# Attention product of an image kernel as three fp32r products of high and low parts, with two buffers for v

## The chip, the cores and the metric

The kernel runs on the 8 cores of one Trainium2 chip. Each core works on its own. Of each of the four images one core takes the upright copy and one the copy rotated by 180 degrees, and each gives one half of the output image. The metric is the device time of the slowest core in microseconds. A core has TensorE (PE, matmuls), VectorE (DVE), ScalarE (ACT), GpSimd (POOL) and SyncE (SP), which here only issues DMAs. The engines run their own queues in order and wait for each other by semaphores.

## The reference, cut to what matters

The first of two layers takes an image x of 192 channels and 128x128 pixels. The change is about these lines of it (b = 4, c = 192, 6 heads of 32 channels):

```python
qkv = conv2d(conv2d(x1, w_qkv), w_dw, padding=1, groups=3 * c)
q, k, v = jnp.split(qkv, 3, axis=1)
...
attn = jnp.einsum('bhcn,bhdn->bhcd', q, k) * temp
attn = conv2d(attn, w_head, padding=1)
attn = jax.nn.softmax(attn, axis=-1)
out = jnp.einsum('bhcd,bhdn->bhcn', attn, v).reshape(b, c, h, w)
out = conv2d(out, w_proj)
x2 = x1 + out
x3 = x2.reshape(b, c, hw).transpose(0, 2, 1)
y = layernorm(x3, g2, b2)
y = jax.nn.gelu(y @ w_fc1.T + b_fc1, approximate=False)
y = y @ w_fc2.T + b_fc2
y = jax.nn.gelu(y, approximate=False)
```

The attention is over channels, so attn is a small matrix per image, and the kernel folds it with w_proj into one 192x192 matrix, called mt. What remains per pixel is mt times v, and v is a depthwise 3x3 convolution.

## The kernel before

Five stages run one after the other with barriers between them: attention_statistics (a_ names), attention_and_mlp (b_), gate_and_scan_inputs (c_), selective_scans (d_), output_projection (e_). The change is in attention_and_mlp alone.

That stage walks down the image in 32 steps of 4 rows (512 pixels, a chunk), with 5 more to drain the pipeline. Each engine has a function `step(k)` that says in which order it works on the chunks that are in flight: step k begins chunk k, normalizes chunk k-1, does fc1 of k-2, fc2 of k-3 and the gate's taps of k-4. "Even" and "odd" below mean k.

The convolution that makes v works on pairs of chunks (pair m is chunks 2m and 2m+1). VectorE does it in 18 instructions of two kinds in turns: a "lo" one for channels 0 to 127 on 8 rows (128x1024) and a "hi" one for channels 128 to 191, with the two chunks of the pair stacked on 128 partitions (128x512). The first two read the input rows raw_lo and raw_hi into accumulators in PSUM, the next 14 add to these, and the last two write v_lo and v_hi to SBUF. Inputs and outputs have two buffers, taken in turns by m. `conv(m, lo, hi)` issues instructions lo to hi-1 of pair m. A step of VectorE is: copy the gate's taps of chunk k-5, subtract the mean (center, line 1003), 8 convolution instructions, add_x1 (line 1013: x2 = x1 + attention product, two instructions), normalize (line 1024), one more convolution instruction. Pair 0 is convolved in full before step 0. Of pair m (from 1 on) the first nine instructions are in step 2m-2 and the last nine in step 2m-1.

SyncE's queue goes by steps too. In step s it waits for add_x1 of chunk s and stores x2, loads x1 of chunk s+2, and where s is even issues the three DMAs of raw_lo and raw_hi of pair s/2 + 2 (`load_raw`). Behind these come the gate's taps of chunk s-5 and y of chunk s-3. Pairs 0 and 1 are loaded ahead of the steps.

TensorE's step is: mean of k-1, attend(k, 0), fc2 h=0 of k-3, fc1 t=0 and 1 of k-2, variance of k-1, attend(k, 1), fc2 h=1, fc1 t=2, the gate's product of k-4 (line 1213). attend(k, o) is half of the output channels of mt times v: an fp32 product with v_lo and one with v_hi. Each fp32 product stands in the trace as two MATMUL records. fc1 and fc2 already work with three fp32r products each, of high and low parts. The high part is a value rounded to fp32r, the low part the rest.

ScalarE's step is: squares of k-1, Gelu of y of k-3 (h=0), two Gelus each of hid t=0 and t=1 of k-2, a table load, Ln and Exp (the deviation of k-1), a table load, Gelu of y (h=1), hid t=2, and the rounding of xg of k-1. GpSimd's step is: sum of squares of k-1, hid's low part t=0 and 1 of k-2, sum of x2 of k, hid's low part t=2, xg's low part of k-1.

Of the kernel before, what the change touches and what calls it, by code (L numbers as in the profile page):

```python
# [16 lines left out]
ROWS = 4  # L17
# [696 lines left out]
def attention_and_mlp(nc, d):  # L714

    with ExitStack() as ctx:
# [94 lines left out]
        y_gelu = sem("y_gelu")  # L812
        taps_ready = sem("taps_ready")
        taps_copied = sem("taps_copied")

        loads = [(ln_gb, d["ln2_gb"]), (ln1_gb, d["ln1_gb"]), (w1, d["w1"]), (b1, d["b1"]), (w2, d["w2"]), (b2, d["b2"]), (wsa[:, :, 0:9], d["wsa"]), (wv, d["wv"])]
        x1v, x2v, yv = (d[k].rearrange("b (h p) n -> b p h n", h=2) for k in ("x1", "x2", "y"))
# [109 lines left out]
        def _(pool):  # L927
# [30 lines left out]
            def split_hid_low(k, t):  # L958

                pool.wait_ge(h_gelu, k.q * 3 + t + 1)  # L960
                if k.q >= 2:
                    pool.wait_ge(y_ready, k.q * 2 - 2)
                nc.gpsimd.tensor_tensor(hid_low[k.p][:, t], hid[k.p][:, t], hid_high[k.p][:, t].bitcast(FP32),  # L963
                                        ALU.subtract).then_inc(h_split, 1)

            def step(k):
                if k.back(1).is_real:
                    sum_squares(k.back(1))
                for t in range(2):
                    if k.back(2).is_real:  # L970
                        split_hid_low(k.back(2), t)
                if k.is_real:
                    sum_x2(k)
                if k.back(2).is_real:
                    split_hid_low(k.back(2), 2)
                if k.back(1).is_real:
                    split_xg_low(k.back(1))
# [4 lines left out]
        def _(dve):  # L982
# [43 lines left out]
            def conv(m, lo, hi):  # L1026

                if m >= CHUNKS // 2:
                    return
                for i in range(lo, hi):  # L1030
                    (dy, dx), t, high = TAPS[i // 2], i // 2, i % 2
                    raw, acc, v = ((raw_lo, acc_lo, v_lo), (raw_hi, acc_hi, v_hi))[high]
                    window = raw[m % 2][:, dy:dy + (ROWS if high else 2 * ROWS), dx:dx + WW]
                    w = wv[:, high, t:t + 1]
                    if m or t:
                        dve.wait_ge(conv_seq, m * VTAPS + i - 1)
                    if t == 0:
# [33 lines left out]
        def _(act):  # L1071
# [33 lines left out]
            def gelu_y(k, h):  # L1105
# [4 lines left out]
                act.wait_ge(y_ready, k.q * 2 + h + 1)  # L1110
                nc.scalar.activation(y[k.p][:, h], y_ps[h], ACT.Gelu, bias=b2[:, h:h + 1]).then_inc(y_gelu, 1)

            def step(k):
# [22 lines left out]
        def _(pe):  # L1136
# [40 lines left out]
            def attend(k, o):  # L1177

                m, g = divmod(k.q, 2)
                if o == 0:  # L1180
                    pe.wait_ge(mt_loaded, MT_DMAS * DMA)
                    pe.wait_ge(conv_seq, (m + 1) * VTAPS)
                    pe.wait_ge(x2_ready, k.q)
                to = slice(P * o, P * o + P)
                nc.tensor.matmul(o_ps[:, o], mt_lo[:, to], v_lo[m % 2][:, g * ROWS:(g + 1) * ROWS].rearrange("p r w -> p (r w)"),
                                 start=True, stop=False)
                last = nc.tensor.matmul(o_ps[:, o], mt_hi[g][:, to], v_hi[m % 2][:].rearrange("p r w -> p (r w)"),
                                        start=False, stop=True)
                if o == 1:
                    last.then_inc(o_ready, 1)  # L1190

# [1782 lines left out]
```

## Time and profile before

| | us |
|---|---|
| median of 3 runs | 3069.75 (3066.29 to 3075.84) |
| the profiled execution | 3066.23 |
| its span on the slowest core (core 6) | 3064.4 |
| spans of the other cores | 3045.8 to 3063.2 |
| the stage of the change in that span | about 599 to 1120 |
| TensorE busy in the whole span | 2504.0 |
| VectorE | 2571.7 |
| ScalarE | 2359.7 |
| GpSimd | 2217.6 |

All eight cores have a mean granted TensorE clock of 0.913 to 0.920. The rows further down are of core 6. Times in them are us from the start of the span. A timeline row has the start, the duration, the engine, the line of the kernel, the operation with output and inputs, and in brackets how long the engine was idle before it and what ended that. Two rows in a row of one engine can overlap by some hundredths, since instructions are pipelined. Shares over the whole span mix five stages with different limits, so the stage is read from windows inside it.

### The profile page before, as it was taken

The page shows a single profiled execution, that of the slowest core. Times are in us where ns is not written, and L with a number is a line of the kernel's source. Part 1 is how long each engine was busy: PE and PEld are TensorE (multiplying, and loading weights), DVE is VectorE, ACT ScalarE, POOL GpSimd, SP SyncE. Part 2 cuts the span into 40 slices and gives each one's busy share as a digit, 9 for nine tenths or more (in the row PEclk, how much of TensorE's full clock was granted, in tenths as well). Part 3 has the DMA queues.
Part 4 walks back from the last instruction along what each step waited for, and adds up shares of the span by engine and source line. Part 5 has one row for each costly group of instructions (what it writes and reads, how often), then busy time and mean ns, then how long its engine had stood idle before and what let it go on. Part 6 is the DMA issues. An engine that isn't in the chain of part 4 may idle for free. (4 is left out here: it accounts for less than half of the span.)

```text
span 3064.4 us, 32149 instructions; the slowest of 8 cores (3045.8 to 3064.4 us)
## 1 busy us (share of the span) xinstructions
PE 2504.0 (82%) x7841; PEld 1148.0 (37%) x7876; DVE 2571.7 (84%) x2731; ACT 2359.7 (77%) x3304; POOL 2217.6 (72%) x1536
## 2 busy tenths in 40 slices
PE   6999998389999968998876887777788777777868
PEld 3454444245555532322212222333123444444322
DVE  5899998688888715988876999999799899999968
ACT  5999998257777746886666888888688899999833
POOL 5899998345556535777645776898669999999953
PEclk9999999589999978997767999999899988999979
DMA  3222221244444324663335540002721344342258
GB/s 106 68 78 78 73 78 52 66 103 108 121 115 129 89 68 123 180 171 112 108 104 97 81 62 25 14 15 35 203 62 48 83 89 84 91 90 64 73 130 215
DMA packets 205895, 282.84 MB, mean 92 GB/s; under 512 B 46784, under 2 KB 94848, under 8 KB 203440
## 3 DMA queue, kind: packets, MB, share of 16 engines
q1 hardware_dynamic: 205712, 280.78, 36.6%
q8 instruction: 68, 1.11, 0.2%
q14 instruction: 115, 0.94, 0.1%
HBM read 173.89 MB, written 106.82 MB: 92 GB/s over the span
## 5 line engine op out<-in xcount | busy, mean ns | idle before, releaser
L2247 POOL TENSOR_TENSOR d_hc<-d_h,d_hc 128x512 f32<-128x512 f32 (+2 forms) x384 | 624.7, 1630 | 140.2 <-DVE d_h L2310 101.2
L2310 DVE TENSOR_TENSOR_SCAN d_h<-d_da,d_h,d_b_ps 128x512 f32<-128x512 f32 x495 | 611.3, 1267 | 13.0 <-issue 6.2
L2523 PE MATMUL d_y_ps<-d_hc,d_ident 128*128 128x256 f32 (+1 forms) x1280 | 488.3, 507 | 74.7 <-POOL d_hc L2247 73.0
L2378 ACT ACTIVATE d_da<-d_dt,d_zero,d_a 128x512 f32<-128x512 f32 x512 | 382.4, 804 | 0.4
L302 POOL TENSOR_TENSOR a_qk<-a_qk,a_prod 128x512 f32<-128x512 f32 x264 | 336.4, 1274 | 51.3 <-ACT a_prod L533 32.3
L2292 DVE TENSOR_TENSOR d_b_ps<-d_b_ps,d_du 128x1024 f32<-128x1024 f32 (+1 forms) x272 | 311.7, 1146 | 29.0 <-POOL d_du L2222 17.7
L2523 PEld LDWEIGHTS d_y_ps<-d_hc,d_ident 128*128 128x128 f32 x1280 | 242.1, 204 | 230.1 <-issue 129.6
L352 DVE SCALAR_TENSOR_TENSOR a_acc_ps<-a_raw,a_wdw,a_acc_ps 128x512 f32<-128x512 f32 x462 | 309.6, 746 | 0.0
L647 PE MATMUL a_qkv_ps<-a_x,a_wqkv 96*128 96x512 f32 (+1 forms) x640 | 307.5, 605 | 0.1
L2389 ACT COPY d_hc<-d_c_ps 128x512 f32<-128x512 f32 (+2 forms) x320 | 239.5, 748 | 78.6 <-PE d_c_ps L2483 76.9
L2222 POOL TENSOR_TENSOR d_du<-d_dt,d_u 128x512 f32<-128x512 f32 x176 | 248.7, 1413 | 57.9 <-ACT d_dt L2368 36.8
L2469 PE MATMUL d_raw_ps<-d_dts,d_w_dt 128*64 128x512 f32 (+1 forms) x480 | 204.5, 656 | 67.3 <-ACT d_dt L2368 47.4
L2310 DVE TENSOR_TENSOR_SCAN d_h<-d_b_ps,d_h,d_bt 128x512 f32<-128x512 f32 x185 | 227.6, 1264 | 35.5 <-issue 34.5
L2228 POOL TENSOR_TENSOR d_bt<-d_bt,d_du 128x1024 f32<-128x1024 f32 (+1 forms) x112 | 228.9, 2044 | 16.2 <-DMA d_bt<-bc 0.3
L2483 PE MATMUL d_c_ps<-d_bcs,d_sel 128*64 128x256 bf16 (+3 forms) x768 | 158.1, 320 | 100.8 <-ACT d_hc L2389 100.3
L963 POOL TENSOR_TENSOR b_hid_low<-b_hid,b_hid_high 128x512 fp32r<-128x512 f32 x96 | 122.1, 1272 | 152.2 <-ACT b_hid L1082 148.4
L2483 PE MATMUL d_b_ps<-d_bcs,d_sel 128*64 128x512 bf16 (+1 forms) x733 | 162.4, 393 | 69.1 <-DVE d_h L2310 65.4
L1783 PE MATMUL c_xz_ps<-c_xg,c_w_in 96*128 96x512 f32 (+2 forms) x384 | 215.5, 703 | 0.0
L533 ACT ACTIVATE a_prod<-a_raw,a_consts,a_wdw 128x512 f32<-128x512 f32 x264 | 210.6, 813 | 5.1 <-ACTq L497 0.5
L2368 ACT ACTIVATE d_dt<-d_raw_ps,d_dt_bias 128x512 f32<-128x512 f32 x176 | 120.9, 687 | 82.0 <-PE d_raw_ps L2469 80.8
L2483 PEld LDWEIGHTS d_c_ps<-d_bcs,d_sel 128*64 128x64 bf16 (+1 forms) x768 | 61.8, 105 | 240.2 <-ACT d_hc L2389 150.6
L647 PEld LDWEIGHTS a_qkv_ps<-a_x,a_wqkv 96*128 96x128 f32 (+1 forms) x640 | 109.1, 183 | 104.7 <-issue 104.7
(256 smaller groups left out, 5609.0 us busy)
## 6 DMA issues: line engine op xcount, KB each, us to landing
d_bt<-dts_turned SPq DMA_DIRECT2D x64, 512.0 KB, 5.1
a_x_in<-in_x SPq DMA_DIRECT2D x32, 384.0 KB, 3.9
x<-a_x SPq DMA_DIRECT2D x32, 384.0 KB, 3.0
v<-a_v_raw SPq DMA_DIRECT2D x32, 384.0 KB, 4.5
b_x<-x SPq DMA_DIRECT2D x32, 384.0 KB, 5.4
x<-b_x SPq DMA_DIRECT2D x32, 384.0 KB, 3.6
y<-b_y SPq DMA_DIRECT2D x32, 384.0 KB, 3.6
c_y<-y SPq DMA_DIRECT2D x32, 384.0 KB
```

The source lines that it names most:

```text
L302: ins = nc.gpsimd.tensor_tensor(qk[k.p][:, 0], qk[k.p][:, 0], prod[(k.c * PTAPS + t - 1) % PRODS][:], ALU.add)
L352: ins = nc.vector.scalar_tensor_tensor(qk[k.p][:, src] if t == 8 else acc_ps[n][:], window, w, acc_ps[n][:], ALU.mult, ALU.add)
L647: last = nc.tensor.matmul(qkv_ps[n % 2][0:cut.stop - cut.start], wqkv[:, h, cut], x1[k.p][:, h], start=(h == 0), stop=(h == 1))
L2222: nc.gpsimd.tensor_tensor(x.shaped(du[x.p][:]), x.shaped(dt[x.n % DT_DEPTH][:]), x.of_u(u), ALU.mult).then_inc(du_ready, 1)
L2228: nc.gpsimd.tensor_tensor(bt_of(x), bt_of(x), du[x.p][:].unsqueeze(1).broadcast_to([LANES, x.by_pool, UNIT]), ALU.mult).then_inc(bt_ready, 1)
L2247: nc.gpsimd.tensor_tensor(c, states, c, ALU.mult).then_inc(hc_ready, 1)
L2292: nc.vector.tensor_tensor(b_ps[:, n], b_ps[:, n], du[x.p][:].unsqueeze(1).broadcast_to([LANES, states, UNIT]), ALU.mult).then_inc(dbu_read ...
L2310: nc.vector.tensor_tensor_scan(x.run(h[x.p][:, n]), x.run(da_of(x, n)), x.run(bt_of(x)[:, n - x.by_dve] if by_pool else b_ps[:, n]), initi ...
L2378: nc.scalar.activation(da_of(x, n), dt[x.n % DT_DEPTH][:], ACT.Exp, scale=a[:, x.tile, o:o + 1], bias=zero[:, 0:1]).then_inc(da_ready, 1)
L2389: nc.scalar.copy(hc_of(x)[on, 2 * q:2 * q + 2], c_of(x, q)[on]).then_inc(cs_ready, 1)
L2483: return nc.tensor.matmul(out[lanes], pick.broadcast_to([LANES, lanes.stop - lanes.start]), moving, start=True, stop=True)
L2523: last = nc.tensor.matmul(out, ident[:], hc_of(x)[:, state], start=(state == 0 and not (x.o and x.columns)), stop=(state == STATES - 1))
```

## The change

The attention product uses three fp32r products instead of one fp32 product: high part of mt times high part of v, high times low, low times high. For each half o of the output and each of v_lo and v_hi that is three matmuls of 512 columns where there was one fp32 matmul.

- mt is rounded once by ScalarE (`round_mt`) and its low part formed once by GpSimd (`split_mt_low`), ahead of the steps.
- v_lo and v_hi each get two buffers for a high and two for a low part. ScalarE rounds pair m in step 2m-1 behind the squares (`round_v`). GpSimd subtracts in the same step: v_hi's low part behind the sum of squares, v_lo's behind the sum of x2.
- So that v is finished by then, the convolution is moved one step earlier: the first nine instructions of pair m are now in step 2m-3 and the last nine in step 2m-2. Those of pair 1 that would be in step -1 stand ahead of step 0.
- TensorE's attend waits for v_split (both subtractions of the pair) instead of the convolution. VectorE's last two instructions of a pair wait for v_split of the pair two before instead of o_ready.
- SyncE's queue is as it was.

```diff
+            def split_v_lo(m):
+
+                pool.wait_ge(v_rounded, 2 * m + 2)
+                if m >= 2:
+                    pool.wait_ge(o_ready, 2 * m - 2)
+                nc.gpsimd.tensor_tensor(v_lo_low[m % 2][:], v_lo[m % 2][:], v_lo_high[m % 2][:].bitcast(FP32),
+                                        ALU.subtract).then_inc(v_split, 1)
...
+            def split_mt_low():
+                pool.wait_ge(mt_rounded, 1)
+                for i, mt in enumerate((mt_lo, mt_hi[0], mt_hi[1])):
+                    last = nc.gpsimd.tensor_tensor(mt_parts[1][i][:], mt[:], mt_parts[0][i][:].bitcast(FP32), ALU.subtract)
+                last.then_inc(mt_split, 1)
...
             def step(k):
+                if k.is_first:
+                    split_v_lo(0)
+                    split_v_hi(0)
+                    split_mt_low()
                 if k.back(1).is_real:
                     sum_squares(k.back(1))
+                ahead = k.q // 2 + 1
+                splits_v = k.q % 2 and ahead < CHUNKS // 2
+                if splits_v:
+                    split_v_hi(ahead)
                 for t in range(2):
                     if k.back(2).is_real:
                         split_hid_low(k.back(2), t)
                 if k.is_real:
                     sum_x2(k)
+                if splits_v:
+                    split_v_lo(ahead)
                 if k.back(2).is_real:
                     split_hid_low(k.back(2), 2)
...
                         if t == 8 and m >= 2:
-                            dve.wait_ge(o_ready, 2 * m - 2)
+                            dve.wait_ge(v_split, 2 * m - 2)
...
             def step(k):
-                ahead, half = k.q // 2 + 1, k.q % 2 * (VTAPS // 2)
+                ahead, half = (k.q + 1) // 2 + 1, (k.q + 1) % 2 * (VTAPS // 2)
                 if k.is_first:
                     conv(0, 0, VTAPS)
+                    conv(1, 0, VTAPS // 2)
...
+            def round_v(m):
+
+                act.wait_ge(conv_seq, (m + 1) * VTAPS)
+                if m >= 2:
+                    act.wait_ge(o_ready, 2 * m - 2)
+                nc.scalar.copy(v_hi_high[m % 2][:], v_hi[m % 2][:]).then_inc(v_rounded, 1)
+                nc.scalar.copy(v_lo_high[m % 2][:], v_lo[m % 2][:]).then_inc(v_rounded, 1)
...
             def step(k):
                 late, old, now = k.back(3), k.back(2), k.back(1)
+                if k.is_first:
+                    round_v(0)
+                    round_mt()
                 if now.is_real:
                     square(now)
+                if k.q % 2 and k.q // 2 + 1 < CHUNKS // 2:
+                    round_v(k.q // 2 + 1)
...
                 if o == 0:
-                    pe.wait_ge(mt_loaded, MT_DMAS * DMA)
-                    pe.wait_ge(conv_seq, (m + 1) * VTAPS)
+                    pe.wait_ge(mt_split, 1)
+                    pe.wait_ge(v_split, 2 * m + 2)
                     pe.wait_ge(x2_ready, k.q)
                 to = slice(P * o, P * o + P)
-                nc.tensor.matmul(o_ps[:, o], mt_lo[:, to], v_lo[m % 2][:, g * ROWS:(g + 1) * ROWS].rearrange("p r w -> p (r w)"),
-                                 start=True, stop=False)
-                last = nc.tensor.matmul(o_ps[:, o], mt_hi[g][:, to], v_hi[m % 2][:].rearrange("p r w -> p (r w)"),
-                                        start=False, stop=True)
+                rows = slice(g * ROWS, (g + 1) * ROWS)
+                for n, (w, lo, hi) in enumerate(((0, v_lo_high, v_hi_high), (0, v_lo_low, v_hi_low), (1, v_lo_high, v_hi_high))):
+                    nc.tensor.matmul(o_ps[:, o], mt_parts[w][0][:, to], lo[m % 2][:, rows].rearrange("p r w -> p (r w)"),
+                                     start=(n == 0), stop=False)
+                    last = nc.tensor.matmul(o_ps[:, o], mt_parts[w][1 + g][:, to], hi[m % 2][:].rearrange("p r w -> p (r w)"),
+                                            start=False, stop=(n == 2))
```

Three places of the order show what moved. The first is VectorE around step 5. b_x20 and b_x21 are the two buffers of x2, so b_x20 is written by add_x1 of an even chunk, and raw_lo1 and raw_lo0 are the input rows of pairs 3 and 4. In the kernel before, the end of step 5 (from add_x1 of chunk 5 on) and the start of step 6:

```order
L1013 SCALAR_TENSOR_TENSOR b_x21<-b_x11,b_ln1_gb,b_o_ps 96x512 x2
L1024 TENSOR_TENSOR b_xg0<-b_xn0,b_stat_ps 96x1024
L1043 SCALAR_TENSOR_TENSOR b_v_hi1<-b_raw_hi1,b_wv,b_acc_hi 128x512
L1051 COPY b_taps1<-b_mlp_ps1 64x512
L1003 TENSOR_TENSOR b_xn1<-b_x21,b_stat_ps 96x1024
L1039 TENSOR_SCALAR b_acc_lo<-b_raw_lo0,b_wv 128x1024
L1039 TENSOR_SCALAR b_acc_hi<-b_raw_hi0,b_wv 128x512
```

In the changed kernel, the start of step 5:

```order
L1090 COPY b_taps0<-b_mlp_ps1 64x512
L1042 TENSOR_TENSOR b_xn0<-b_x20,b_stat_ps 96x1024
L1078 TENSOR_SCALAR b_acc_lo<-b_raw_lo0,b_wv 128x1024
L1078 TENSOR_SCALAR b_acc_hi<-b_raw_hi0,b_wv 128x512
L1082 SCALAR_TENSOR_TENSOR b_acc_lo<-b_raw_lo0,b_wv,b_acc_lo 128x1024
```

The first instruction on raw_lo0 (pair 4) stood behind the centering of chunk 5 (b_xn1) and stands now behind that of chunk 4 (b_xn0), one step earlier.

The DMAs of these rows in SyncE's queue of the changed kernel, step 4 (the same in both kernels but for the line numbers):

```order
L882 DMA x2<-b_x20 96x2x512
L865 DMA b_x10<-x1 96x2x512
L872 DMA b_raw_lo0<-v 128x10x128
L876 DMA b_raw_hi0<-v 64x6x128 x2
L887 DMA y<-b_y1 96x2x512
```

The loads of pair 4 are still issued behind the store of x2 of chunk 4.

The third place is GpSimd in an odd step of the steady state, in the changed kernel:

```order
L986 TENSOR_TENSOR b_v_hi_low<-b_v_hi,b_v_hi_high 128x512
L970 TENSOR_TENSOR b_hid_low<-b_hid,b_hid_high 128x512 x2
L955 TENSOR_TENSOR b_x_sum<-b_x 96x512
L978 TENSOR_TENSOR b_v_lo_low<-b_v_lo,b_v_lo_high 128x1024
L970 TENSOR_TENSOR b_hid_low<-b_hid,b_hid_high 128x512
L962 TENSOR_TENSOR b_xg_low<-b_xg,b_xg_high 96x1024
L950 TENSOR_TENSOR b_sq_sum<-b_sq 96x512
```

The two subtractions of v are new; between the sum of x2 and the low part of hid (t=2) there was nothing before.

## Rows read from the trace of the kernel before

**Rows 1.** Windows, one step long: stretch, its length, busy us (instructions) of PE, PEld, DVE, ACT, POOL, granted clock, DMA share, GB/s.
```profile
733.47:748.30 14.83, 14.74 (x54) 8.31 (x53) 13.12 (x16) 11.09 (x15) 8.69 (x6) 1.00 0.59 140
```

**Rows 2.** Timeline of TensorE over one step of the steady state.
```profile
731.03 0.39 PE L1162 MATMUL b_mlp_ps<-b_xg_high,b_w_high 96*128 96x512 f32 x1
...
733.83 1.02 PE L1175 MATMUL b_stat_ps<-b_sq_sum,b_mean_w 96*96 96x512 f32 x2
734.68 1.02 PE L1185 MATMUL b_o_ps<-b_v_lo,b_mt_lo 128*96 128x512 f32 x2
735.54 1.02 PE L1187 MATMUL b_o_ps<-b_v_hi,b_mt_hi 128*96 128x512 f32 x2
...
738.47 0.40 PE L1162 MATMUL b_mlp_ps<-b_xg_high,b_w_high 96*128 96x512 f32 x1
...
740.12 1.05 PE L1213 MATMUL b_mlp_ps<-b_y,b_wsa 96*32 96x512 f32 x4
741.10 1.10 PE L1170 MATMUL b_stat_ps<-b_x_sum,b_mean_w 96*96 96x512 f32 x2
...
743.99 0.40 PE L1202 MATMUL b_mlp_ps<-b_hid_low,b_w_high 128*96 128x512 f32 x1
```

**Rows 3.** Timeline of ScalarE in the same step.
```profile
731.31 0.69 ACT L1111 ACTIVATE b_y<-b_mlp_ps,b_b 96x512 f32<-96x512 f32 x1 [1.59 <-PE b_mlp_ps L1202]
...
739.38 0.68 ACT L1111 ACTIVATE b_y<-b_mlp_ps,b_b 96x512 f32<-96x512 f32 x1
...
741.28 1.04 ACT L1103 CAST b_xg_high<-b_xg 96x1024 fp32r<-96x1024 f32 x1
```

**Rows 4.** Timeline of VectorE around the first tap of a pair.
```profile
721.83 1.40 DVE L1013 SCALAR_TENSOR_TENSOR b_x<-b_x,b_ln_gb,b_o_ps 96x512 f32<-96x512 f32 x2 [0.62 <-issue]
...
728.55 1.28 DVE L1039 TENSOR_SCALAR b_acc_lo<-b_raw_lo,b_wv 128x1024 f32<-128x1024 f32 x1
...
735.28 0.74 DVE L1043 SCALAR_TENSOR_TENSOR b_acc_hi<-b_raw_hi,b_wv,b_acc_hi 128x512 f32<-128x512 f32 x1
736.66 1.40 DVE L1013 SCALAR_TENSOR_TENSOR b_x<-b_x,b_ln_gb,b_o_ps 96x512 f32<-96x512 f32 x2 [0.63 <-issue]
```

**Rows 5.** Timeline of GpSimd in the same step.
```profile
738.14 1.29 POOL L948 TENSOR_TENSOR b_x_sum<-b_x 96x512 f32<-96x512 f32 x1 [1.45 <-DVE b_x L1013]
...
742.70 2.39 POOL L955 TENSOR_TENSOR b_xg_low<-b_xg,b_xg_high 96x1024 fp32r<-96x1024 f32 x1
```

**Rows 6.** Timeline of SyncE's queue in the same (even) step, issues only.
```profile
738.09 0.31 SPq L875 DMA_DIRECT2D x<-b_x  x1
...
738.93 0.80 SPq L865 DMA_DIRECT2D b_raw_lo<-v  x1
739.77 1.68 SPq L869 DMA_DIRECT2D b_raw_hi<-v  x2
```

**Rows 7.** The tile raw_hi, all 32 loads: time from issue to landing.
```profile
DMA to landing us min/median/max: 5.8/7.8/9.8
```

**Rows 8.** Timeline of TensorE after idle gaps, in the lead-in and in the drain.
```profile
638.59 2.02 PE L1170 MATMUL b_stat_ps<-b_x_sum,b_mean_w 96*96 96x512 f32 x2 [4.81 <-POOL b_x_sum L948]
...
644.24 0.52 PE L1162 MATMUL b_mlp_ps<-b_xg_low,b_w_high 96*128 96x512 f32 x1
...
1095.35 1.05 PE L1213 MATMUL b_mlp_ps<-b_y,b_wsa 96*32 96x512 f32 x4 [1.79 <-ACT b_y L1111]
1097.84 0.47 PE L1202 MATMUL b_mlp_ps<-b_hid_high,b_w_high 128*96 128x512 f32 x1 [1.44 <-POOL b_hid_low L963]
...
1098.70 0.63 PE L1202 MATMUL b_mlp_ps<-b_hid_high,b_w_high 128*96 128x512 f32 x1
...
1101.26 0.63 PE L1162 MATMUL b_mlp_ps<-b_xg_high,b_w_high 96*128 96x512 f32 x1
```

**Rows 9.** Timeline of VectorE: add_x1 of chunks 0, 1 and 31.
```profile
623.33 1.40 DVE L1013 SCALAR_TENSOR_TENSOR b_x<-b_x,b_ln_gb,b_o_ps 96x512 f32<-96x512 f32 x2
...
635.80 1.40 DVE L1013 SCALAR_TENSOR_TENSOR b_x<-b_x,b_ln_gb,b_o_ps 96x512 f32<-96x512 f32 x2
...
1077.66 1.40 DVE L1013 SCALAR_TENSOR_TENSOR b_x<-b_x,b_ln_gb,b_o_ps 96x512 f32<-96x512 f32 x2 [8.03 <-PE b_o_ps L1187]
```

**Rows 10.** The tile raw_lo, instruction group of line 1043: ns min/median/max, first and last start.
```profile
L1043 DVE SCALAR_TENSOR_TENSOR b_acc_lo<-b_raw_lo,b_wv,b_acc_lo x112: 1274/1278/1282, 601.1 to 1044.2; 128x1024 f32<-128x1024 f32 x112
```

More of the change, by code:

```diff
@@ L754, in attention_and_mlp @@
         raw_hi = [sb(f"raw_hi{p}", [2 * HI, ROWS + 2, WW + 2]) for p in range(2)]
+        mt_parts = [[sb(f"mt_{part}{i}", [LO, C], FP32R) for i in range(3)] for part in ("high", "low")]
         v_lo = [sb(f"v_lo{p}", [LO, 2 * ROWS, WW]) for p in range(2)]
         v_hi = [sb(f"v_hi{p}", [2 * HI, ROWS, WW]) for p in range(2)]
+        v_lo_high, v_lo_low = ([sb(f"v_lo_{part}{p}", [LO, 2 * ROWS, WW], FP32R) for p in range(2)] for part in ("high", "low"))
+        v_hi_high, v_hi_low = ([sb(f"v_hi_{part}{p}", [2 * HI, ROWS, WW], FP32R) for p in range(2)] for part in ("high", "low"))
         x2 = [sb(f"x2{p}", [P, 2, NPX]) for p in range(2)]
@@ L814, in attention_and_mlp @@
         taps_copied = sem("taps_copied")
+        mt_rounded = sem("mt_rounded")
+        mt_split = sem("mt_split")
+        v_rounded = sem("v_rounded")
+        v_split = sem("v_split")
         loads = [(ln_gb, d["ln2_gb"]), (ln1_gb, d["ln1_gb"]), (w1, d["w1"]), (b1, d["b1"]), (w2, d["w2"]), (b2, d["b2"]), (wsa[:, :, 0:9], d["wsa"]), (wv, d["wv"])]
@@ L964, in split_hid_low, with split_v_hi @@
                                         ALU.subtract).then_inc(h_split, 1)
+            def split_v_lo(m):
[4 more added lines that the diff above has]
+                                        ALU.subtract).then_inc(v_split, 1)
+            def split_v_hi(m):
+                pool.wait_ge(v_rounded, 2 * m + 1)
+                if m >= 2:
+                    pool.wait_ge(o_ready, 2 * m - 2)
+                nc.gpsimd.tensor_tensor(v_hi_low[m % 2][:], v_hi[m % 2][:], v_hi_high[m % 2][:].bitcast(FP32),
+                                        ALU.subtract).then_inc(v_split, 1)
+            def split_mt_low():
[3 more added lines that the diff above has]
+                last.then_inc(mt_split, 1)
             def step(k):
+                if k.is_first:
+                    split_v_lo(0)
+                    split_v_hi(0)
+                    split_mt_low()
                 if k.back(1).is_real:
                     sum_squares(k.back(1))
+                ahead = k.q // 2 + 1
+                splits_v = k.q % 2 and ahead < CHUNKS // 2
+                if splits_v:
+                    split_v_hi(ahead)
                 for t in range(2):
@@ L1111, in gelu_y, with round_mt @@
                 nc.scalar.activation(y[k.p][:, h], y_ps[h], ACT.Gelu, bias=b2[:, h:h + 1]).then_inc(y_gelu, 1)
+            def round_v(m):
+                act.wait_ge(conv_seq, (m + 1) * VTAPS)
+                if m >= 2:
+                    act.wait_ge(o_ready, 2 * m - 2)
+                nc.scalar.copy(v_hi_high[m % 2][:], v_hi[m % 2][:]).then_inc(v_rounded, 1)
+                nc.scalar.copy(v_lo_high[m % 2][:], v_lo[m % 2][:]).then_inc(v_rounded, 1)
+            def round_mt():
+                act.wait_ge(mt_loaded, MT_DMAS * DMA)
+                for i, mt in enumerate((mt_lo, mt_hi[0], mt_hi[1])):
+                    last = nc.scalar.copy(mt_parts[0][i][:], mt[:])
+                last.then_inc(mt_rounded, 1)
             def step(k):
                 late, old, now = k.back(3), k.back(2), k.back(1)
+                if k.is_first:
+                    round_v(0)
+                    round_mt()
                 if now.is_real:
                     square(now)
+                if k.q % 2 and k.q // 2 + 1 < CHUNKS // 2:
+                    round_v(k.q // 2 + 1)
                 if late.is_real:
```

## The prediction

> **What bounds the kernel now.** I read the busy shares by windows first, then the timelines of one step on each engine, then SyncE's queue. The change touches only the second of five stages (attention product and MLP, about 599 to 1120 us of the trace), and the barriers on both sides of it keep the other stages as they are. In its steady state the stage takes 14.83 us for one step of 4 image rows. A window of just that length has 14.74 us of TensorE, 13.1 of VectorE, 11.1 of ScalarE and 8.7 of GpSimd, at full granted clock [rows 1]. So TensorE looks like the bound. The timeline shows that it is so only in one half of a step. From the end of fc1's second block (733.83) the gate product starts 6.29 us later, at 740.12 [rows 2], and it starts right behind the Gelu of y at 739.38 [rows 3]: ScalarE's run of two Gelus, a table load, Ln, Exp, a table load and one Gelu of y ends last there. TensorE's own work in that stretch (variance, attend o=1, fc2, fc1) ends about 0.26 us earlier. In the other half (gate product, mean, attend o=0, fc2, two fc1 blocks) TensorE alone sets the pace. VectorE follows: its eight convolution taps take 7.4 us (728.55 to 735.94), and add_x1 comes after them, 8.11 us after the first tap [rows 4].
>
> **The matmuls.** An fp32 product of 512 columns takes 0.86 us (734.68 to 735.54), and six fp32r ones take 1.40 (731.03 to 733.83 holds twelve) [rows 2]. Each half of attend goes from 2 x 0.86 = 1.72 to 6 x 0.233 = 1.40 us, which saves 0.32. For o=0 that is on the path. For o=1 it only makes TensorE wait 0.32 longer for ScalarE. So all else equal a step would take 14.51 instead of 14.83, and 29 full-pace steps give back 9.3 us, not the 18.6 that the matmuls save.
>
> **The splits.** ScalarE's two roundings cost about 1.04 for 1024 columns and 0.6 for 512, in every second step. They stand where ScalarE waits 1.59 us for fc2 [rows 3], so they cost nothing there; without that cover they would cost up to 1.7 us in each pair. GpSimd's subtractions are bounded by its 2.39 us for 96x1024 and 1.29 for 96x512 [rows 5]. The one for v_hi fits in a gap. The one for v_lo comes directly behind x2's sum and must end before the next step's attend. At the old pace mean and attend came late enough for that; I come back to it.
>
> **The shift of the convolution** decides. The change starts every convolution one step earlier, but leaves the loads of its input where they were. Before, the tap that needs the load for pair m ran in step 2m-2; now it runs in step 2m-3. SyncE issues that load in its step 2m-4, behind the store of x2, which waits for add_x1 of that same step. So now only the mean and the centering lie between add_x1 and the first tap. In the trace a first tap could start 5.3 us after x2 is ready (721.83 + 1.40 to 728.55) [rows 4]. The load is not there by then: x2 is ready at 738.06, the store goes out at 738.09, raw_lo at 738.93, and the two raw_hi issues from 739.77 to 741.45, the second one starting about 740.8 [rows 6]; raw_hi lands 7.8 us (5.8 to 9.8) after its issue [rows 7]. The last one lands about 3.0 + 7.8 = 10.8 us after x2 is ready. VectorE stands still for some 5.5 us in steps 1, 3, ..., 27, which is 14 times, and add_x1 of that step is queued behind the eight taps.
>
> An odd step, from add_x1 to add_x1: 1.40 + 10.8 + 0.1 for the wake-up + 7.4 = 19.7 us. Everything else in it is done by then, also TensorE, which runs out of work about 3 us before the next sum.
>
> The even step behind it starts with all engines waiting for add_x1, so now the new subtraction is on the path. Counted from add_x1: x2's sum starts at 1.48 (736.66 to 738.14) and takes 1.25, then v_lo 2.39 as for 96x1024 [rows 4, 5]: 5.1. I take that row because column counts agree; a subtraction of 128x1024 at twice the 512-column price would be 2.6. Attend o=0 from 5.2 to 6.6; fc2 2.07 (738.47 - 735.54 - 0.86) to 8.65; two fc1 blocks 2.80, held 0.1 by the low part of xg, to 11.55; variance 0.85 to 12.4; attend o=1 to 13.8; 0.25 until add_x1 starts: 14.05 [rows 2]. VectorE's own run would be ready at 12.8. A pair thus takes 19.7 + 14.05 = 33.75 us against 29.66.
>
> **TensorE's clock.** In each pair TensorE is idle for about 3 us, does the mean (0.9), and is idle again for 1.4, until v_lo is split. The lead-in shows what follows such gaps: after 4.81 us idle, mean, attend and the first fc1 product up to the second one's start take 5.65 us (638.59 to 644.24) where the warm engine takes 2.89 for mean, attend and first fc2 (741.10 to 743.99), 2.8 more; in the drain, after idle gaps of 1.79 and 1.44, the fp32r products come 0.43 apart (1098.70 to 1101.26) instead of 0.23, for eight of them, 1.6 more [rows 2, 8]. 
>
> **The lead-in.** The first half of the second convolution is now ahead of the first add_x1: 7.4 + 1.2 = 8.6 us, so add_x1 of step 0 moves from 623.33 [rows 9] to 631.9. The roundings, splits and cold attend that follow the first convolution's end at 616 add up to about 12.5 us and hide under the 16 us of taps. Step 1 has a late load too: add_x1 of step 1 comes 19.7 later, at 651.6 (before 635.80).
>
> **The sum.** From add_x1 of step 1 to that of step 31: 14 even steps (2 to 28) x 14.05 = 196.7, 13 odd steps (3 to 27) x 19.7 = 256.1, and 3 steps without convolution x 14.5 = 43.5, together 496.3. It ends at 1147.9 where it was 1077.66 [rows 9], 70.2 later. The clock adds 14 x 2.0 = 28. The drain stays. The profiled execution took 3066.2 (span 3064.4), so 3066.2 + 98.2 = 3164.4. That execution is 0.1% under the median of the runs, so I say 3165.
>
> **Rivals.** (1) The clock does not fall, or only where no work waits: 3066.2 + 70 = 3136. For it: the mean breaks the gap; against it: the drain shows a fall with shorter gaps. 0.17. (2) The load hides. It would have to land within 5.3 us of x2's store instead of 10.8, and then the planned gain is left: 3066.2 + 8.6 - 9.3 = 3065.5, and, should ScalarE's half give way too, 3066.2 + 8.6 - 18.6 = 3056. That is the side of "not slower". Nothing in the trace speaks for it: the shortest landing of raw_hi is 5.8 after an issue that itself comes 2.7 after x2. 0.04. (3) The loads land in 6 us, since the queue is emptier after a stall: 14 x 1.8 us less, and 3140 with the clock term, 3112 without. 0.04. (4) Contention: VectorE and GpSimd get in each other's way with the added 2.39 + 1.29 us of GpSimd in a pair. If VectorE lost all of that, 15 x 3.7 = 55 us more, 3220. Against it: all 112 inner taps of raw_lo take 1.274 to 1.282 us, whatever GpSimd does beside them [rows 10]. 0.03. The Trainium skill (SBUF — State Buffer, Who interferes with whom) says that the two exclude each other when a VectorE instruction has two SBUF inputs and GpSimd reads SBUF; a wide reading of it would give this rival, but the taps have one input in SBUF and the accumulator in PSUM.
>
> **Chances and range.** Forecast as summed: 0.72. Its own range: landing between 10.4 and 11.2 after x2 (14 x 0.4 = 6 us either way), the clock between 1.6 and 2.8 (-6, +11), v_lo at 2.6 (+3), and the scatter of the runs, 3 below to 6 above the median: 3150 to 3190. With rival 1 the range is 3130 to 3192. A measurement of this kernel can tell 0.3%, about 9 us, from no change. Slower by more: 0.96; within: 0.03; faster: 0.01 (both out of rival 2).
>
> **What would show it.** In the profile after: VectorE's first tap (line 1078) waiting some 5 us for the DMA of raw_lo or raw_hi, 14 times; add_x1 starting 19.7 and about 16 us apart in turns; TensorE's first attend product of every even step waiting for v_lo_low; granted clock under 1 in the stage, where it was 1.00; add_x1 of step 0 about 8.6 us later. The prediction is wrong if the first taps don't wait, and too high by up to 28 us if the clock stays at 1.00.

## The result and the profile after

The changed kernel takes 3153.35 us and the kernel before 3072.8 in the same comparison (medians of four executions each). Here and in all that follows the executions in the chip's slower state are left out, one of each here, and the rest has medians of 3152.64 (3152.11 to 3154.05) and 3069.75, 82.9 us apart: a ratio of 1.0275 [1.0251, 1.0299]. A ratio in this text can differ by 0.1% from the quotient of the two medians beside it. The forecast of 3165 was 12 us too high.

The profiled execution took 3154.05 us with a span of 3152.0 on core 2 (the other cores 3137.3 to 3151.7). All rows of after are of core 2. The first part of its page, busy time of each engine in the whole span:

```profile
PE 2543.0 (81%) x8004; PEld 1190.9 (38%) x8004; DVE 2569.7 (82%) x2731; ACT 2380.2 (76%) x3339; POOL 2276.1 (72%) x1571
```

VectorE has as much work as before (2571.7), TensorE 39 us more (part of its work is at the lower clock), and the span has grown by 87.6. So most of the time is in waits. Measured from the first instruction of attention_and_mlp to the first of the next stage, that stage takes 548.4 us before (median of the cores, 545.9 to 550.2) and 631.6 after (629.2 to 642.8). The other stages are the same within the scatter of the cores. All of the loss is where the change is.

The list of waits of after, from 650 to 1160 us: engine, line, what it waits for, us in total, times, the longest:

```profile
DVE b_acc_lo L1078 <- DMA b_raw_hi<-v: 63.0, 13, 6.4
...
PE b_stat_ps L1229 <- POOL b_x_sum L955: 47.7, 15, 8.3
...
PE b_o_ps L1246 <- issue: 7.4, 14, 1.3
```

The first row is new: the first tap of a pair waits for its input, 4.8 us each time (with the one of step 1 it is 14 times, 68.0 us). Before, that tap never waited [rows 4]. VectorE over one odd step, from add_x1 to add_x1:

```profile
801.62 1.40 DVE L1052 SCALAR_TENSOR_TENSOR b_x<-b_x,b_ln_gb,b_o_ps 96x512 f32<-96x512 f32 x2 [1.89 <-issue]
...
813.87 1.29 DVE L1078 TENSOR_SCALAR b_acc_lo<-b_raw_lo,b_wv 128x1024 f32<-128x1024 f32 x1 [5.12 <-DMA b_raw_hi<-v]
...
821.26 1.39 DVE L1052 SCALAR_TENSOR_TENSOR b_x<-b_x,b_ln_gb,b_o_ps 96x512 f32<-96x512 f32 x2
```

And SyncE's queue at its head, the counterpart of [rows 6]:

```profile
803.05 0.31 SPq L882 DMA_DIRECT2D x<-b_x  x1
803.41 0.45 SPq L865 DMA_DIRECT2D b_x<-x  x1
803.90 0.80 SPq L872 DMA_DIRECT2D b_raw_lo<-v  x1
804.74 2.27 SPq L876 DMA_DIRECT2D b_raw_hi<-v  x2
```

x2 is ready at 803.02, its store goes out at once, and the loads behind it. The tap starts 10.85 us after x2, and add_x1 of the next step 7.39 after the tap. The even step behind it, on TensorE and then on GpSimd:

```profile
824.05 1.10 PE L1229 MATMUL b_stat_ps<-b_x_sum,b_mean_w 96*96 96x512 f32 x2 [3.10 <-POOL b_x_sum L955]
826.42 0.71 PE L1246 MATMUL b_o_ps<-b_v_lo_high,b_mt_high 128*96 128x512 f32 x1 [1.26 <-issue]
...
831.19 0.63 PE L1263 MATMUL b_mlp_ps<-b_hid_high,b_w_low 128*96 128x512 f32 x1
831.62 0.57 PE L1263 MATMUL b_mlp_ps<-b_hid_high,b_w_high 128*96 128x512 f32 x1
832.02 0.39 PE L1263 MATMUL b_mlp_ps<-b_hid_low,b_w_high 128*96 128x512 f32 x1
```

```profile
822.74 1.26 POOL L955 TENSOR_TENSOR b_x_sum<-b_x 96x512 f32<-96x512 f32 x1 [6.24 <-DVE b_x L1052]
823.96 2.35 POOL L978 TENSOR_TENSOR b_v_lo_low<-b_v_lo,b_v_lo_high 128x1024 fp32r<-128x1024 f32 x1
```

TensorE stands still for 3.10 us, does the mean, waits for v_lo's low part (ready at 826.31) and starts attend at 826.42. The twelve products from 826.42 to 831.19 come 0.43 apart instead of 0.23: the lower of the clock's two levels, 1.2 GHz for 2.4. Two steps earlier the fall shows sooner, in the mean itself:

```profile
789.05 2.02 PE L1229 MATMUL b_stat_ps<-b_x_sum,b_mean_w 96*96 96x512 f32 x2 [2.42 <-POOL b_x_sum L955]
791.41 0.71 PE L1246 MATMUL b_o_ps<-b_v_lo_high,b_mt_high 128*96 128x512 f32 x1 [0.33 <-issue]
...
794.05 0.58 PE L1263 MATMUL b_mlp_ps<-b_hid_high,b_w_high 128*96 128x512 f32 x1
794.47 0.39 PE L1263 MATMUL b_mlp_ps<-b_hid_low,b_w_high 128*96 128x512 f32 x1
```

There only the six products of attend are slow behind it, and attend starts no later (5.14 us after add_x1, above 5.16), since it waits for v_lo anyway. Windows of three steps, even, odd, even, with the columns of [rows 1]:

```profile
786.27:801.62 15.35, 12.60 (x41) 7.47 (x40) 12.93 (x15) 6.68 (x9) 10.57 (x7) 0.78 0.29 81
801.62:821.26 19.64, 18.55 (x75) 11.33 (x73) 12.57 (x14) 17.15 (x23) 10.41 (x8) 1.00 0.48 115
821.26:837.79 16.53, 12.47 (x39) 8.09 (x40) 12.85 (x16) 6.29 (x8) 10.56 (x7) 0.79 0.26 75
```

From step 4 on the clock is down in the even steps alone. On this core, over steps 2 to 28, the odd ones take 19.2 us in the mean and the even ones 15.64, where a step took 14.83 [rows 1]. The cores differ: the mean of the odd steps goes from 18.98 us on core 4 to 19.96 on core 7.

### The profile page after: what moved, and what is told of

Same layout as the page of the kernel before. It is cut to its first block and busy times, and to the rows that moved or that the text cites. A ratio compares the mean times of both kernels' runs of the same rounds, so it can differ in the third digit from the quotient of the medians.

```text
span 3152.0 us, 32552 instructions; the slowest of 8 cores (3137.3 to 3152.0 us)
## 1 busy us (share of the span) xinstructions
PE 2543.0 (81%) x8004; PEld 1190.9 (38%) x8004; DVE 2569.7 (82%) x2731; ACT 2380.2 (76%) x3339; POOL 2276.1 (72%) x1571
## 5 line engine op out<-in xcount | busy, mean ns | idle before, releaser
L302 POOL TENSOR_TENSOR a_qk<-a_qk,a_prod 128x512 f32<-128x512 f32 x264 | 336.4, 1274 | 51.3 <-ACT a_prod L533 32.2
L2544 PE MATMUL d_b_ps<-d_bcs,d_sel 128*64 128x512 bf16 (+1 forms) x768 | 172.0, 396 | 65.6 <-DVE d_h L2371 64.4
L1844 PE MATMUL c_xz_ps<-c_xg,c_w_in 96*128 96x512 f32 (+2 forms) x384 | 222.2, 722 | 0.0
```

Source lines behind the costliest of these rows:

```text
L302: ins = nc.gpsimd.tensor_tensor(qk[k.p][:, 0], qk[k.p][:, 0], prod[(k.c * PTAPS + t - 1) % PRODS][:], ALU.add)
L2544: return nc.tensor.matmul(out[lanes], pick.broadcast_to([LANES, lanes.stop - lanes.start]), moving, start=True, stop=True)
```

## Experiments

**The theory**: the shift costs nearly all of it, because the first tap now waits for loads that are issued behind add_x1 of the step before. The three products themselves give a little back, and each even step pays for the clock that falls in the gaps. **The rivals**: the work of splitting, or GpSimd's added load, costs the time; or the fp32r attend is slow of itself.

**1. The loads one step earlier.** All of the change stays; SyncE issues a pair's loads one step earlier, in front of the step in which the first tap needs them.

```diff
+            load_raw(2)
...
-                    if s % 2 == 0 and s // 2 + 2 < CHUNKS // 2:
-                        load_raw(s // 2 + 2)
+                    if s % 2 and (s + 5) // 2 < CHUNKS // 2:
+                        load_raw((s + 5) // 2)
```

> The changed kernel, but SyncE issues the loads of raw_lo and raw_hi of pair m in its step 2m-5 instead of 2m-4 (those of pair 2 ahead of the steps). Theory A (the late loads are the cause): no first tap waits for a DMA, the steady step is 14.5 us, add_x1 of chunk 0 stays at 632, add_x1 of chunk 31 comes near 1077, and the time is 3066 + 8.6 - 9.3, about 3065 us beside a kernel before of 3066 to 3070. Theory B (the splits and their waits cost the time, the loads only sit beside them): it stays above 3120.

Measured: 3070.97 against 3068.67, 1.0014 [0.9997, 1.0032]. The loss is gone. VectorE in an odd step of this run (core 5), from add_x1 over the first tap to add_x1:

```profile
800.68 1.40 DVE L1053 SCALAR_TENSOR_TENSOR b_x<-b_x,b_ln_gb,b_o_ps 96x512 f32<-96x512 f32 x2
807.72 1.28 DVE L1079 TENSOR_SCALAR b_acc_lo<-b_raw_lo,b_wv 128x1024 f32<-128x1024 f32 x1
...
815.17 1.40 DVE L1053 SCALAR_TENSOR_TENSOR b_x<-b_x,b_ln_gb,b_o_ps 96x512 f32<-96x512 f32 x2
```

The tap waits for nothing, and the step is 14.49 us, odd or even. The splits and GpSimd's added work are all still in this kernel, so the rival that they cost the time falls with this run: what they cost here is no more than what the products save.

**2. The shift alone.** The kernel before with the new places of the convolution and nothing else: fp32 attend, no splits.

```diff
-                ahead, half = k.q // 2 + 1, k.q % 2 * (VTAPS // 2)
+                ahead, half = (k.q + 1) // 2 + 1, (k.q + 1) % 2 * (VTAPS // 2)
                 if k.is_first:
                     conv(0, 0, VTAPS)
+                    conv(1, 0, VTAPS // 2)
```

> The kernel before with nothing but the shift of the convolution (first half of pair m in step 2m-3): attend in fp32, no rounding, no subtraction. Theory A: VectorE waits some 5 us for raw_hi 14 times, odd steps of 19.2 us, even steps of 13.1 us (attend no longer waits for v_lo's low part) plus 0 to 1.6 for the clock, so 3116 to 3138 us. Theory B: only the longer lead-in is left, 3075 us.

Measured: 3139.55 (3137.42 to 3149.91), 1.0238 [1.0209, 1.0267]: 71 of the 83 us, and 1.5 above the top of what I expected. Its odd steps take about 19.0 us, its even ones 13.17 or 14.86. VectorE's waits (core 6, 650 to 1140 us) and windows of two even steps:

```profile
DVE b_acc_lo L1039 <- DMA b_raw_hi<-v: 64.4, 13, 6.0
```

```profile
752.84:766.01 13.17, 10.99 (x39) 5.93 (x36) 12.85 (x16) 7.46 (x10) 8.63 (x6) 1.00 0.33 94
785.22:800.08 14.86, 12.19 (x37) 6.41 (x36) 12.92 (x15) 6.95 (x9) 8.60 (x6) 0.89 0.29 82
```

The same wait, with not one fp32r attend in the kernel. And the clock falls here too, in 11 of the 13 even steps from 4 to 28. The mean of each of these two, on TensorE:

```profile
755.64 1.10 PE L1171 MATMUL b_stat_ps<-b_x_sum,b_mean_w 96*96 96x512 f32 x2 [2.18 <-POOL b_x_sum L948]
...
788.01 1.81 PE L1171 MATMUL b_stat_ps<-b_x_sum,b_mean_w 96*96 96x512 f32 x2 [2.67 <-POOL b_x_sum L948]
```

An even step in which it fell takes 1.7 us more, just over the 0 to 1.6 of the expectation. Here attend doesn't wait for v_lo, so the gap ahead of the mean is enough by itself.

**3. Shift and early loads with fp32 attend**, the first two edits together on the kernel before. Against experiment 1 it leaves only the products and the splits.

> The kernel before with the shift of the convolution and the loads one step earlier, attend still in fp32. Theory A: it pays the 8.6 us of lead-in and nothing else, 3075 us, and is 9.3 us (0.3%) above the same kernel with fp32r products, since only one half of attend is on the path (14.83 against 14.51 us a step). If both halves counted, the difference would be 19 us.

Measured: 3076.26, 1.0020 [1.0002, 1.0037]. Steady steps take 14.80 to 14.83 us, in experiment 1 14.47 to 14.50: 0.33 less with fp32r, where the prediction had 0.32. The stage takes 556.7 us here (median of the cores) and 547.8 there, so the products are worth about 9 us net of all splits (prediction 9.3); the medians of the slowest core show 5.3 of it. It also shows what the shift costs with the loads out of the way: the stage is 8.3 us longer than before's 548.4, the lead-in.

**4. Queue or latency?** The wait of 5 us could be the load's own latency, or the DMAs that were issued ahead of it: the x2 store and the x1 load of 384 KB each. Here the raw loads go ahead of those two, still behind the same add_x1.

```diff
+                    if s % 2 == 0 and s // 2 + 2 < CHUNKS // 2:
+                        sp.wait_ge(x2_ready, s + 1)
+                        load_raw(s // 2 + 2)
...
-                    if s % 2 == 0 and s // 2 + 2 < CHUNKS // 2:
-                        load_raw(s // 2 + 2)
```

> The changed kernel, but in an even step SyncE issues raw_lo and raw_hi ahead of the store of x2 and the load of x1, still behind the same add_x1. Theory A1 (the landing time is bandwidth: 768 KB queue ahead of the loads): they land about 7 us after x2 is ready instead of 10.8, odd steps shrink from 19.2 to 15.7, 3104 us. Theory A2 (7.8 us is a latency from the issue, whatever is queued): they land only the 0.84 us earlier that the issue moves, 3141 us.

Measured: 3083.85, 1.0051 [1.0032, 1.0070], 69 us faster than the changed kernel by an order of issue alone, and 20 under the lower of the two expectations, since the clock no longer falls (below). The waits of core 2, from 650 to 1080 us, and VectorE over a pair:

```profile
DVE b_acc_lo L1079 <- DMA b_raw_hi<-v: 18.2, 13, 2.6
```

```profile
782.73 1.40 DVE L1053 SCALAR_TENSOR_TENSOR b_x<-b_x,b_ln_gb,b_o_ps 96x512 f32<-96x512 f32 x2 [1.21 <-issue]
790.69 1.29 DVE L1079 TENSOR_SCALAR b_acc_lo<-b_raw_lo,b_wv 128x1024 f32<-128x1024 f32 x1 [0.84 <-DMA b_raw_hi<-v]
798.09 1.40 DVE L1053 SCALAR_TENSOR_TENSOR b_x<-b_x,b_ln_gb,b_o_ps 96x512 f32<-96x512 f32 x2
812.27 1.40 DVE L1053 SCALAR_TENSOR_TENSOR b_x<-b_x,b_ln_gb,b_o_ps 96x512 f32<-96x512 f32 x2 [0.54 <-issue]
```

The odd step is 15.36, the tap 6.56 us after x2 (784.13) where it was 10.85: 4.3 us less. SyncE's queue shows where they come from:

```profile
784.15 0.39 SPq L872 DMA_DIRECT2D b_raw_lo<-v  x1
784.58 1.32 SPq L876 DMA_DIRECT2D b_raw_hi<-v  x2
785.95 0.67 SPq L882 DMA_DIRECT2D x<-b_x  x1
```

The issue of raw_hi ends 1.77 us after x2 here (784.58 + 1.32) and 3.99 in the changed kernel (804.74 + 2.27), so 2.2 of the 4.3 us is the issue. From there to the tap it is 4.8 us instead of 6.9: the other 2.1 is the landing, with the two transfers out of its way. Over the 14 waits of core 2 the tap comes 3.3 us earlier in the mean, 2.0 by the issue and 1.2 by the landing. So the answer is both: of the 10.4 us from x2 to the tap 7.1 remain with the loads first, and of the 3.3 that the order gives back more than half is only that the queue gets to them sooner. And the even step is 14.18 us: with no 3 us gap before it the clock stays up, here in 12 of the 13 even steps from 4 to 28, and what is left is the 14.05 of my sum. The Trainium skill (DMA: Bandwidth & Descriptors, Queues, rings and completion order) says that a DMA engine takes a ring's descriptors in the order of their issue; this run agrees, since the order alone made the landing 2.1 us shorter in this pair.

**5. Is the even step's excess the clock?** The changed kernel with matmuls that nobody reads (fp32, 384 columns) in TensorE's gaps: four at the end of odd steps, one between mean and attend of even ones. The computation is kept whole.

```diff
+                if k.is_real and not k.q % 2 and 6 <= k.q <= 28:
+                    nc.tensor.matmul(y_ps[0][:, 0:HID], mean_w[:], w1[:, 0], start=True, stop=True)
...
+                if k.is_real and k.q % 2 and 4 <= k.q < 28:
+                    pe.wait_ge(h_gelu, old.q * 3 + 3)
+                    for _ in range(4):
+                        nc.tensor.matmul(y_ps[0][:, 0:HID], mean_w[:], w1[:, 0], start=True, stop=True)
```

> The changed kernel with matmuls that nobody reads in TensorE's idle gaps around the late add_x1: four fp32 products of 384 columns at the end of each odd step from 5 on, one behind the mean of the even step after it. The computation is otherwise whole. If the clock's fall is what makes even steps 15.6 us instead of 14.05, the granted clock stays near 1.00 in the stage, even steps take 14.2 (as with the loads issued first, where the gap was short), odd ones stay at 19.2, and the time is 3153 - 13 x 1.5 = 3133 us. If the even step's excess has another cause, it stays at 3153.

The five executions of this kernel lie between 3135.18 and 3268.6 us, so its times give no verdict, and it is read by steps. An odd and an even step of the profiled run, core 5, and the start of attend in the even one:

```profile
765.10:784.60 19.50, 18.59 (x76) 11.39 (x74) 12.57 (x15) 17.16 (x23) 10.42 (x8) 1.00 0.51 117
784.60:798.74 14.14, 13.47 (x49) 7.87 (x50) 12.84 (x16) 6.30 (x8) 10.63 (x7) 1.00 0.30 87
```

```profile
789.76 0.44 PE L1246 MATMUL b_o_ps<-b_v_lo_high,b_mt_high 128*96 128x512 f32 x1 [0.62 <-issue]
```

The odd step is as long as ever, and the even one 14.14 us at clock 1.00, where it was 15.35 or 16.53 at 0.78 and 0.79. TensorE still waits for v_lo in it; attend starts 5.16 us after add_x1 in both kernels. On all eight cores the even steps from 4 to 28 take 14.2 to 14.4 us in the mean, where the changed kernel's take 15.7 to 15.9. So the clock is the even step's excess over 14.05, nearly all of it. The Trainium skill (TensorE: Matmul & The Clock Gate, Part 1) says that the gate is released by activity and falls back when the engine is idle; the trace agrees, since work that nobody needs keeps it up.

**6. v_lo's low part ahead of the sum of x2** in GpSimd's step, everything else as changed.

```diff
+                if splits_v:
+                    split_v_lo(ahead)
                 if k.is_real:
                     sum_x2(k)
-                if splits_v:
-                    split_v_lo(ahead)
```

> The changed kernel with the subtraction of v_lo ahead of the sum of x2 in GpSimd's queue instead of behind it. Theory A: it leaves the path of the even step, attend follows the mean, and VectorE's own run bounds: 13.2 us without a fall of the clock and up to 14.9 with it (both values stand in the shift-only kernel), odd steps stay at 19.2: 3153 - 14 x 0.8 to 2.4, 3120 to 3142 us. A rival says that the gap before attend is the clock's doing and the position of v_lo does not matter: 3153.

Measured: 3140.99, 1.0229 [1.0198, 1.0259], 12 us under the changed kernel. The stage is 14.6 us shorter (617.0 by 631.6, medians of the cores). In the mean of the eight cores the even steps from 4 to 28 take 14.6 us instead of 15.8, and the odd ones 19.3 instead of 19.4. The wait for v_lo was on the path. Attend now starts 3.3 us after add_x1 when the mean runs at the full clock and 3.8 when it runs slow, where it was 5.15 either way: without the wait a slow mean is on the path. The clock still falls, behind the gap ahead of the mean alone, as in experiment 2.

**7. Can the rest be had? The gate's product later.** Experiment 1, with the gate's product moved behind mean and attend(k, 0) of the next step, so that TensorE would not wait there for ScalarE's Gelu of y; VectorE's center moves ahead of copy_taps with it.

```diff
+                if k.back(5).is_real:
+                    gate_taps(k.back(5))
...
-                if k.back(4).is_real:
-                    gate_taps(k.back(4))
```

> The kernel with the loads one step earlier, and in it the gate's product of chunk k-4 moved from the end of a step to behind mean and attend(k, 0) of the next; VectorE centers before it copies the gate's taps. If ScalarE's chain up to the Gelu of y is what holds TensorE there (0.26 us before, 0.6 with the shorter attend), TensorE alone bounds and a step takes 14.49 - 0.6 = 13.9 us, 29 of them 17 us less, 3055 beside a kernel before of 3072. If TensorE's own work is the bound, nothing changes: 3072.

Measured: 3089.51, 1.0068 [1.0044, 1.0091]. The expectation failed. The steps of core 0 are 14.34 and 15.80 us in turns, with 17.4 in four of the 13 even steps from 4 to 28, in which the clock falls too:

```profile
762.68:780.08 17.40, 16.05 (x58) 9.17 (x57) 12.94 (x15) 11.00 (x15) 10.98 (x7) 0.90 0.56 132
```

TensorE, GpSimd and VectorE in one of the steps of 15.8:

```profile
797.23 1.10 PE L1230 MATMUL b_stat_ps<-b_x_sum,b_mean_w 96*96 96x512 f32 x2
799.60 0.45 PE L1247 MATMUL b_o_ps<-b_v_lo_high,b_mt_high 128*96 128x512 f32 x1 [1.27 <-issue]
```

```profile
797.14 2.35 POOL L979 TENSOR_TENSOR b_v_lo_low<-b_v_lo,b_v_lo_high 128x1024 fp32r<-128x1024 f32 x1
```

```profile
802.23 0.68 DVE L1091 COPY b_taps<-b_mlp_ps 64x512 f32<-64x512 f32 x1 [2.65 <-PE b_mlp_ps L1275]
...
810.24 1.39 DVE L1053 SCALAR_TENSOR_TENSOR b_x<-b_x,b_ln_gb,b_o_ps 96x512 f32<-96x512 f32 x2
```

With the gate's product gone from in front of it, the mean starts 2.81 us after add_x1 (794.42) instead of 4.44 [rows 2, 4]. v_lo's low part is ready at 799.49, 5.07 after add_x1. That had been hidden, and is now on the path. The gate's product comes behind attend, so VectorE's copy_taps waits 2.65 us for it, and eight taps and add_x1 are queued behind the copy. I had moved the product and not asked who waits for it.

**8. The same move on the kernel before.** Neither v_lo's split nor the shift is there.

> The kernel before with only this same move of the gate's product and the centering. By the trace TensorE waits 0.26 us in a step for the Gelu of y, so a step takes 14.57 instead of 14.83 and the time is 3072 - 8 = 3064 us. The rest of the gain with fp32r products, 14.57 to 13.9, is then the two halves of attend together.

Measured: 3070.42 against 3070.81, 0.9998 [0.9976, 1.0020]; the expected 8 us didn't come. On six cores of the profiled execution the stage takes 542.6 to 544.4 us, 5 less than before, with steady steps of 14.66 (expected 14.57). On cores 2 and 3 it takes 565. Windows of one step of core 2, early and later:

```profile
730.38:747.50 17.12, 17.12 (x54) 9.60 (x53) 12.49 (x15) 11.10 (x15) 8.66 (x6) 0.81 0.26 73
830.96:845.62 14.66, 14.66 (x54) 8.23 (x53) 12.39 (x16) 10.99 (x15) 8.70 (x6) 1.00 0.30 84
```

TensorE is busy in 17.12 of 17.12 us, with the same 54 records, at a granted clock of 0.81. Core 0, of the same die, at the same time:

```profile
730.00:747.00 17.00, 17.00 (x64) 9.96 (x63) 15.27 (x17) 11.67 (x15) 10.73 (x8) 1.00 0.42 97
```

So in this execution the move shortens the steps of six cores, and two cores pay it back. That the move brings the lower clock is not shown. The profiles of experiments 4 and 5 have the same 0.81 on a pair of cores in the first stage, which none of these edits touches, and neither of the two has the gate's product moved. Core 4 of experiment 5 there, and core 6 of the same execution:

```profile
100.00:150.00 50.00, 49.88 (x152) 26.79 (x151) 40.33 (x60) 41.74 (x72) 40.11 (x32) 0.81 0.25 71
100.00:150.00 50.00, 46.62 (x173) 25.92 (x172) 45.99 (x68) 46.78 (x81) 45.30 (x36) 1.00 0.27 78
```

**9. All moved together.** Experiment 7 with both of its waits mended: v_lo's low part is formed right behind v_hi's, ahead of the sum of x2, and copy_taps stands behind the first two convolution instructions.

```diff
                 if splits_v:
                     split_v_hi(ahead)
+                    split_v_lo(ahead)
...
+                conv(ahead, half, half + 2)
                 if k.back(5).is_real:
                     copy_taps(k.back(5))
...
-                conv(ahead, half, half + 8)
+                conv(ahead, half + 2, half + 8)
```

> The kernel with loads one step earlier and the gate's product later, and the two things in its way moved as well: GpSimd subtracts v_lo right behind v_hi (ahead of the low part of hid), and VectorE copies the gate's taps behind the first two convolution instructions of a step. If attend's wait for v_lo (even steps 15.8 us) and VectorE's wait for the gate (odd steps 14.34) were what made the version with the gate's product later slower, TensorE's own 13.85 us bound a step: 29 x 0.64 less than 14.49, 3072 - 18 = 3054 us. If a TensorE without any idle time is granted a lower clock (0.81 on two cores of the version before with the gate later), the stage gets longer on those cores by 2.5 us a step for as long as it lasts, and the slowest core stays at 3070 or more.

Measured: 3059.05 against 3068.57, 0.9975 [0.9955, 0.9995], and 94 us under the changed kernel: this version beats both, the kernel before by a quarter of a per cent, and is 5 us above the expected 3054. A window one step long, core 7:

```profile
900.00:914.00 14.00, 14.00 (x57) 8.70 (x56) 13.03 (x14) 10.77 (x15) 10.15 (x8) 1.00 0.69 162
```

TensorE is without a gap, steps are 14.06 to 14.12 us, and the stage 534.6 to 537.3 on every core. Against the 14.66 of experiment 8 that is 0.57 of the 0.64 us that both halves of attend save: the products pay nearly in full, but only once nothing else sets the pace. The clock of 0.81 didn't come in the profiled run, though TensorE is as busy as in experiment 8. One of the seven executions, without a profile, took 3075.2 us, with mean clocks of 0.898 and 0.896 on cores 2 and 3 and 0.907 to 0.915 on the others.

## Why the prediction was right, and where a size was off

- **What bounds the kernel, and the gain of 0.32 a step**: held. 14.80 to 14.83 with fp32 and 14.47 to 14.50 with fp32r (experiments 1 and 3), and the other half of attend paid only with the gate's product out of the way (experiment 9).
- **The splits cost ScalarE nothing, and GpSimd's v_lo is on the path of even steps**: held. The subtraction takes 2.35 us (2.39 taken), and attend starts 5.16 us after add_x1 (5.2 predicted). Without that wait 12 us come back, and 1.2 in each even step (experiment 6).
- **The shift of the convolution decides**: held. The first tap waits 14 times, and experiments 1 and 2 show it from both sides.
- **The odd step**: 19.7 predicted, 19.2 in the mean of core 2. The landing doesn't fit this core: 19.2 - 1.40 - 7.4 = 10.4 us from x2 to the first tap, for the 10.9 in the sum (10.8 and 0.1 for the wake-up). The tile raw_hi of after has, on core 2 and on core 6,

```profile
DMA to landing us min/median/max: 5.4/7.0/7.8
DMA to landing us min/median/max: 5.4/7.9/8.6
```

where it was 5.8/7.8/9.8 on core 6 before [rows 7]. On core 6, from which the prediction's rows are, the odd steps take 19.85 us, so there the term fits; the landing differs from core to core, and the working had one core's. On core 2, over 13 odd steps and step 1 (18.45), that is 8 us.
- **The clock term**: 2.0 per even step predicted, 1.6 measured on core 2 (15.64 - 14.05), over 14 steps 6 us. Step 2 of the lead-in (13.39) is in that mean; without it the term is 1.8. Its two shapes stand in the windows: 1.3 where the six products of attend are slow, and 2.5 where six of fc2 are slow as well. The lower one lies under my bound of 1.6, which was eight slow products from the drain; the slow mean, which the lead-in's 2.8 has in it, is covered by the wait for v_lo.
- **The lead-in**: 8.6 predicted; add_x1 of step 0 is at 631.70, 8.4 later.
- **The sum**: the last add_x1 was predicted at 1175.9 (1147.9 and 28) and is at 1162.33, 13.6 earlier: 8 from the landing, 6 from the clock. In the profiled execution it is 10.4, since the rest of the span grew by 3. That it comes out so near is in part luck with the cores: on cores 6 and 7 the last add_x1 is at 1172.21 and 1172.66, 3 to 4 us before the predicted time, and core 2 is the slowest only because the rest of its span is 11 to 18 us longer than theirs.
- **The rivals**: the clock fell; where it was kept up, even steps took the 14.05 that the first rival has (14.14 in experiment 5, 14.18 in 4). The load did not hide, nor did it land in 6 us (rival 3): the second raw_hi takes 7.0 to 8.1 us in the mean of its 14 late loads, whichever core one takes. Contention fell: the inner taps of raw_lo take the same time beside a GpSimd with more to do, as the tile's row of after says (instructions of line 1082, ns min/median/max):

```profile
L1082 DVE SCALAR_TENSOR_TENSOR b_acc_lo<-b_raw_lo,b_wv,b_acc_lo x112: 1271/1279/1284, 600.9 to 1113.7; 128x1024 f32<-128x1024 f32 x112
```

Before it was 1274/1278/1282 [rows 10].

## What to carry to other kernels

When work is moved ahead in a pipeline, look up where its inputs are issued: a step moved forward without its loads turns their slack into a wait, and the loads' place behind other transfers of the same queue counts beside their latency. A faster product on an engine that is only sometimes the bound gives back what the bound half holds; the rest comes only when the waits around it move too, each with what is queued behind it. A stall costs twice where TensorE's clock falls in the gap, so price the first work behind it at the slow clock, and take off what waits for something else anyway.

## What the hardware showed that I had not expected

- **A clock of 0.81 on a TensorE without a gap** (experiment 8): eight steps of 17.1 us on cores 2 and 3, then 14.66 again, and 1.00 all through this on cores 0 and 1 of the same die. In experiment 5 it came on cores 4 and 5 in the first stage, in experiment 4 on cores 6 and 7: a pair of neighbours each time. The Trainium skill (TensorE: Matmul & The Clock Gate, Part 1) tells of a peak-current limiter that takes a whole die to 13/16 of the clock under load. The ratio agrees (13/16 is 0.8125), the whole die does not: two of its four cores kept 1.00. What sets it off wasn't tried. A TensorE without gaps is neither enough, as the profile of experiment 9 shows, nor needed: in that first stage cores at 1.00 are busy for 46.6 of 50 us.
- **The clock fell without the wait for v_lo too**: in experiment 2 one even step stayed at 1.00 behind an idle gap of 2.18 us, and another fell behind one of 2.67, before its mean was through. In experiment 7 it fell in the step of 17.4 us, whose longest gap is one of 1.27 ahead of attend, and stayed up in the step of 15.82 with the same gap.
- **The order of issue behind one wait is worth 3.3 us a time in the mean, and 4.3 in the pair shown** (experiment 4). More than a third of that is in the landing, with no transfer changed in its size.
